# A new order for the first two chunks of a two-layer attention kernel on VectorE and ScalarE

**Profile.** The page is one execution under the profiler, slowest core; times in us unless marked ns, Lnnn a source line. Parts: engine busy times, 40 slices in busy tenths (PEclk is TensorE's granted clock), DMA queues, the critical chain, the costliest instruction groups (busy, mean ns, idle before and its releaser), DMA issues.

```text
span 1413.7 us, 25061 instructions
## 1 busy us (share of the span) xinstructions
PE 1301.9 (92%) x9490; PEld 931.3 (66%) x9490; DVE 1132.6 (80%) x2892; ACT 783.0 (55%) x1486; POOL 142.0 (10%) x153
## 2 busy tenths in 40 slices
PE   5999999879799999999999848898999999999988
PEld 2444444558677878777787635575777777686867
DVE  4899999778869686877868888668898888888775
ACT  4999889854465565656565463535353534444213
POOL 0000000111010101010102000010202111110100
PEclk9999999989999999999999979898999999999999
DMA  9333233530111110102030320000000000000000
GB/s 379 113 69 75 68 94 84 151 99 31 38 38 46 31 46 31 46 31 73 5 123 19 148 75 1 23 16 8 9 23 1 23 1 23 1 16 9 8 1 23
DMA packets 26533, 74.18 MB, mean 52 GB/s; under 512 B 3992, under 2 KB 5156, under 8 KB 25136
## 3 DMA queue, kind: packets, MB, share of 16 engines
q1 hardware_dynamic: 25840, 71.62, 16.3%
q10 hardware_dynamic: 576, 0.98, 0.2%
HBM read 49.52 MB, written 23.07 MB: 51 GB/s over the span
## 4 chain that ended last, share of the span: by engine, by line
PE 62%; DVE 30%; ACT 5%; issue 3%; DMA 1%; SPq 0%; ACTq 0%; DVEq 0%
PE psum L616 12%; PE psum L966 8%; PE psum L937 7%; PE psum L725 6%; DVE work L1818 4%; PE psum L664 4%; DVE ffn_mem L1935 4%; PE psum L980 3%; DVE work L1949 3%; PE psum L1005 3%; PE psum L883 2%; PE psum L629 2%; PE psum L674 2%; PE psum L960 1%; PE psum L650 1%
## 5 line engine op out<-in xcount | busy, mean ns | idle before, releaser
L616 PE MATMUL psum<-h_all,w_big 128*128 128x256 f32 x1024 | 243.5, 386 | 11.1 <-ACT work L1269 11.1
L616 PEld LDWEIGHTS psum<-h_all,w_big 128*128 128x128 f32 x1024 | 189.9, 192 | 49.8 <-issue 13.5
L1818 DVE SCALAR_TENSOR_TENSOR work<-work,taps 128x248 f32<-128x248 f32 (+30 forms) x558 | 149.5, 347 | 0.0
L570 PE MATMUL psum<-w_big,h_all 128*64 128x512 f32 x512 | 124.0, 606 | 0.0
L937 PE MATMUL psum<-work,w_big 128*128 128x256 f32 x512 | 120.7, 383 | 0.5 <-DVE gru_mem L2355 0.5
L725 PE MATMUL psum<-w_big,gru_mem 128*128 128x256 f32 x512 | 113.6, 379 | 0.5 <-ACT gru_mem L1311 0.5
L966 PE MATMUL psum<-w_big 128*128 128x256 f32 x448 | 107.3, 391 | 0.0
L937 PEld LDWEIGHTS psum<-work,w_big 128*128 128x128 f32 x512 | 96.1, 191 | 16.0 <-DVE gru_mem L2355 3.3
L725 PEld LDWEIGHTS psum<-w_big,gru_mem 128*128 128x128 f32 x512 | 96.9, 190 | 14.7 <-ACT gru_mem L1311 0.6
L966 PEld LDWEIGHTS psum<-w_big 128*128 128x128 f32 x448 | 85.1, 194 | 19.5 <-issue 7.7
L2353 DVE TENSOR_TENSOR gru_mem<-psum,trig 128x256 f32<-128x256 f32 x128 | 53.8, 421 | 47.6 <-PE psum L937 44.6
(11 more groups left out here) (325 smaller groups left out, 2580.9 us busy)
## 6 DMA issues: line engine op xcount, KB each, us to landing
value_rows<-w_emb SPq DMA_DIRECT2D x128, 128.0 KB, 2.3
work<-value_rows SPq DMA_DIRECT2D x16, 1024.0 KB, 5.8
w_big<-in_Wq SPq DMA_DIRECT2D x2, 2048.0 KB, 16.8
w_big<-in_Wo SPq DMA_DIRECT2D x2, 2048.0 KB, 21.7
out<-w_big SPq DMA_DIRECT2D x15, 256.0 KB, 2.0
x_res<-out SPq DMA_DIRECT2D x15, 256.0 KB, 2.7
w_big<-in_Wv SPq DMA_DIRECT2D x1, 2048.0 KB, 17.8
w_big<-in_Wk SPq DMA_DIRECT2D x1, 2048.0 KB, 23.7
```

The lines of the kernel that those rows point to most:

```text
L570: mm = pe.matmul(bank(4 + n)[j * B:(j + 1) * B, :], h_all[:, k, :, 2 * pair + j], w_big[:, 2, k * H * HD + n * 512:k * H * HD + (n + 1) * ...
L616: mm = pe.matmul(bank(n % 2)[:, o * TA:(o + 1) * TA], w_big[:, s, k * H * HD + at:k * H * HD + at + HD], h_all[:, k, bass.ds(i * BA, BA), ...
L1818: ins = dve.scalar_tensor_tensor(dst[:, :, lag:], src[:, :, :T - lag], tap, dst[:, :, lag:], ALU.mult, ALU.add)
```

**Timings so far.**

| what | value |
|---|---|
| median time, three runs | 1414.39 us |
| profiled execution: time, span in the trace | 1415.49 us, 1413.7 us |
| TensorE matmul busy | 1301.9 us (92%) |
| VectorE busy | 1132.6 us (80%) |
| ScalarE busy | 783.0 us (55%) |
| GpSimd busy | 142.0 us (10%) |
| chain that ended last | TensorE 62%, VectorE 30%, ScalarE 5% |
| granted clock of TensorE, mean | 0.975 |
| norms of one unit on VectorE (eleven operations, second unit of chunk 0) | 316.22 to 318.76 us |
| norms of the first unit of chunk 0 on GpSimd | 282.63 us, 5.98 us long |
| one ternary weight on VectorE (three operations, the first) | 338.69 to 342.41 us |
| last attention products of chunk 0, of chunk 1 | 331.91 us, 399.73 us |

**Reference program.**

```python
# x: (64, 32, 256); cond: (64, 256)
x = x + L0_attn(L0_gru(cond, x))          # 16 heads of 128, q and k normed per head, causal
x = x + L0_ffn(L0_conv(x, cond, b))       # ternary weights, activations rounded to 8 bits
x = x + L1_attn(L1_attn_with_adaln(x, cond))
x = x + L1_ffn(L1_conv(x, cond))          # weights rounded to 5 bits, the best of 16 scales per block

def weight_quant(w):                      # L0_ffn
    s = 1.0 / clip(mean(abs(w)), 1e-5)
    return clip(round(w * s), -1, 1) / s

def mse_quant_dequant(w):                 # L1_ffn, blocks of 64
    for s in linspace(0.4, 1.0, 16):
        scale = amax / 15 * s
        deq = clip(round(w / scale), -15, 15) * scale
        err = sum((deq - w) ** 2)         # keep the scale with the smallest err
```

**Modification.** It changes the order of calls in the instruction streams of layer 0. On VectorE, group 1 of the scale trials moves from ahead of chunk 0 to behind its first softmax, groups 2 and 3 to behind its second softmax; the ternary step is split in three, of which one stays at the end of chunk 0, one goes ahead of the second softmax of chunk 1, and one to the end of chunk 1, with the closing choice of scales behind it. The attention sums of chunk 1 go between the two halves of its first softmax. The norms of the first unit go from GpSimd to VectorE. ScalarE's copies of the projection tiles and squares in chunks 0 and 1 are reordered to suit. In every chunk up to the seventh, TensorE's second feed-forward product goes behind projection tile 7; it exists in chunks 2 to 6.

```diff
@@ -765,9 +765,9 @@
                     down_turn(c - 1, 1)
                 qk_tiles(i, 1, (6,))
                 square_sums(2 * i + 1, 2)
+                qk_tiles(i, 1, (7,))
                 if tail:
                     down(c - 1, 1)
-                qk_tiles(i, 1, (7,))
                 outputs(2 * i)
                 square_sums(2 * i + 1, 3)
                 if first:
@@ -1360,22 +1360,28 @@
                 if tail:
                     silu(c - 1, 2)
                 keep_qk(2 * i + 1, (1,))
+                if first:
+                    keep_qk(1, (2,))
+                    rest_squares(0)
+                    keep_qk(1, (3,))
                 if tail:
                     silu(c - 1, 3)
                 exps(2 * i)
-                if first:
-                    rest_squares(0)
                 if tail:
                     hidden_squares(c - 1, 1)
                     keep_hidden(c - 1, 0)
-                keep_qk(2 * i + 1, (2, 3))
-                if ffn:
+                if first:
+                    keep_qk(1, (4, 5))
+                elif not tail:
+                    keep_qk(2 * i + 1, (2,))
+                    keep_x1(c)
+                    keep_qk(2 * i + 1, (3,))
+                else:
+                    keep_qk(2 * i + 1, (2, 3))
                     keep_x1(c)
                 spread_probs(2 * i)
-                keep_qk(2 * i + 1, (4,))
-                if first:
-                    rest_squares(1)
-                keep_qk(2 * i + 1, (5,))
+                if not first:
+                    keep_qk(2 * i + 1, (4, 5))
                 if tail:
                     keep_hidden(c - 1, 1)
                 keep_qk(2 * i + 1, (6, 7))
@@ -1385,9 +1391,9 @@
                     act.wait_ge(wo_sum.sem, GA * i)
                 keep_outputs(2 * i, 0, range(PAIRS))
                 keep_sums(2 * i + 1)
+                keep_means(2 * i + 1)
                 if first:
-                    rest_squares(2)
-                keep_means(2 * i + 1)
+                    rest_squares(1)
                 keep_qk(2 * i + 2, (0,))
                 keep_qk(2 * i + 2, (1, 2, 3, 4))
                 if ffn:
@@ -1398,6 +1404,8 @@
                 keep_qk(2 * i + 2, (7,))
                 keep_outputs(2 * i + 1, 1, range(PAIRS))
                 keep_sums(2 * i + 2)
+                if first:
+                    rest_squares(2)
                 if ffn:
                     keep_yq(c)
 
@@ -1722,7 +1730,8 @@
                 pool.tensor_tensor(h_r, h_ms, minus_half[:, 0:1], ALU.pow).then_inc(hr_on.sem, 1)
 
             def chunk(i, tail, ffn):
-                head_rms(2 * i)
+                if not (isinstance(i, int) and i == 0):
+                    head_rms(2 * i)
                 if tail:
                     hidden_rms(i - 2, 0)
                     hidden_rms(i - 2, 1)
@@ -2013,20 +2022,22 @@
 
 
 
-            def ternary():
+            def ternary_start():
                 dve.wait_ge(raw_sum_all.sem, 1)
                 link(dve.tensor_scalar(cols[:, WM0:WM0 + 3], bank(7)[:, 0:3], 1.0 / (F * D), 1e-5, ALU.mult, ALU.max))
                 link(dve.reciprocal(cols[:, WM0 + 3:WM0 + 6], cols[:, WM0:WM0 + 3]))
-                for j, dst in enumerate((gate_q, up_q, down_q)):
-                    link(dve.tensor_scalar(raw[j], raw[j], cols[:, WM0 + 3 + j:WM0 + 4 + j], MAGIC, ALU.mult, ALU.add))
-                    link(dve.tensor_scalar(raw[j], raw[j], MAGIC, 1.0, ALU.subtract, ALU.min))
-                    ternary_on.raised_by(dve.tensor_scalar(dst.rearrange("p a b -> p (a b)"), raw[j], -1.0, None, ALU.max))
+
+            def ternary(j):
+                dst = (gate_q, up_q, down_q)[j]
+                link(dve.tensor_scalar(raw[j], raw[j], cols[:, WM0 + 3 + j:WM0 + 4 + j], MAGIC, ALU.mult, ALU.add))
+                link(dve.tensor_scalar(raw[j], raw[j], MAGIC, 1.0, ALU.subtract, ALU.min))
+                ternary_on.raised_by(dve.tensor_scalar(dst.rearrange("p a b -> p (a b)"), raw[j], -1.0, None, ALU.max))
 
 
             def head_rms(unit):
                 def hlink(ins):
                     if rms_step.n < rms_step.per_trip:
-                        link(ins, rms_step, unit // 2)
+                        link(ins, rms_step, (unit + 1) // 2)
                     else:
                         ins.then_inc(r_on.sem, 1)
 
@@ -2038,7 +2049,7 @@
                 def ulink(ins):
                     link(ins, soft_step, unit)
 
-                if unit % 2:
+                if unit % 2 or unit == 0:
                     head_rms(unit)
                 dve.wait_ge(s_sum.sem, unit * PAIRS + PAIRS)
                 dve.wait_ge(r_on.sem, unit + 1)
@@ -2156,19 +2167,21 @@
                     weigh(c - 1, 0)
                     quantise_hidden(c - 1, 0, tail_link)
                     hidden(c - 1, 1, (0,))
+                if ffn and not tail:
+                    rest_errors(3)
                 soft_in(2 * i)
+                if ffn and not tail:
+                    dve.wait_ge(x_in, 16 * c + 16)
+                    for g in range(GA):
+                        add_attention(c, g)
                 if tail:
                     hidden(c - 1, 1, (1,))
                     weigh(c - 1, 1)
                 soft_out(2 * i)
                 if first:
                     rest_errors(0)
-                    rest_group(2)
-                    rest_errors(1)
-                elif not tail:
-                    rest_errors(3)
-                    rest_out()
-                if ffn:
+                    rest_group(1)
+                if tail:
                     dve.wait_ge(x_in, 16 * c + 16)
                     for g in range(GA):
                         add_attention(c, g)
@@ -2182,16 +2195,25 @@
                 if tail:
                     add_ffn(c - 1, 1)
                 conv1(range(16, T))
+                if ffn and not tail:
+                    ternary(0)
                 soft_in(2 * i + 1)
+                if first:
+                    rest_errors(1)
                 soft_out(2 * i + 1)
                 if first:
+                    rest_group(2)
+                    rest_group(3)
+                    ternary_start()
+                    ternary(2)
+                    films()
                     rest_errors(2)
-                    rest_group(3)
-                    ternary()
-                    films()
                 if ffn:
                     quantise_y(c, flink)
                     ffn_step.end_trip()
+                if ffn and not tail:
+                    ternary(1)
+                    rest_out()
 
             def last_chunk(i):
                 c = i - 1
@@ -2510,7 +2532,6 @@
             for part in range(5):
                 piece_out(PIECES - 1, part)
             rest_group(0)
-            rest_group(1)
             for i in range(NA - 1):
                 chunk(i)
             last_chunk(NA - 1)
```

**Estimate beforehand.** TensorE was taken to bound the kernel where the change acts. Gains of 10.4 and 8.5 us, less give-back, left 15.5; with 3.1 that made 18.6 us, 1395.8 us; predicted 1396, 8 in 10 between 1391.5 and 1402.

**Outcome.** Change in run time: -1.5%.

The changed kernel takes 1392.38 us (median of four runs, 1390.61 to 1399.04) against 1414.47 us of the kernel before (1413.69 to 1416.43): a ratio of 0.985, with a 95% interval of 0.9833 to 0.9867, or 22.1 us less. The profiled execution took 1392.67 us, its span is 1390.9 us.

A forecast was written before the change was run, and what follows sets the result against it.

The forecast's parts named there:

- The first wait goes, worth 10.4 us: Chunk 0, TensorE: the 9.66 us wait shrinks to about 1.2 us and 3.78 us of matmuls to 1.99; gain about 10.4 us.
- ScalarE's tile copy was stuck behind the exponential: First wait: ScalarE's projection tile copy stood in order behind the first exponential, itself held 9.22 us by VectorE.
- The second wait goes, worth 8.5 us: TensorE's 7.53 us wait for attention sums behind leftover trials goes, with about 1 us of slow matmuls; gain 8.5 us.
- Part is given back at the end of chunk 1, 1.8 and 1.5 us: End of chunk 1: the ternary step before a softmax costs about 1.8 us; the next, behind quantised rows, holds TensorE 1.5 us.
- The product behind tile 7 saves 0.63 us in each of five chunks, 3.1 us: TensorE: moving the second product behind the last tile saves 0.63 us in each of five chunks, 3.1 us.
- The sum of 18.6 us: Whole kernel: 15.5 us left after the give-back, plus 3.1 us from the second product, giving 1395.8 us.
- The way to be slower: VectorE limits both chunks, keeping TensorE waiting over 20 us in new places, about 1418 us; chance of slower 0.03.

**Why the prediction was nearly right, and what it left out.**

The forecast was 1396 us, with 1391.5 to 1402 as its range; 1392.38 us was measured, less than 1 us from the lower end of that range. The main cause of the outcome is that TensorE no longer waits behind work on the other two engines that it does not need yet. Chunk 0 gained 10.91 us and chunk 1 5.29 us net; moving the second product gave 3.45 us; the stretch where layer 0 ends and layer 1 begins, which the change does not touch, gave 2.67 us, and that is the term which the sum did not have.

- *The first wait goes, worth 10.4 us.* Right; 10.91 us measured. The wait of 9.66 us fell to 0.98 us, where 1.2 us had been forecast, at the tile that was named. The prediction called for both the new order on ScalarE and the earlier softmax on VectorE, and both were needed: with ScalarE's exponential put back ahead of its copies chunk 0 lengthened by 5.89 us, and with the trials put back ahead of VectorE's softmax and the norms on GpSimd by 4.24 us. The terms as the prediction writes them, 9.66 less 1.2 and then 3.78 less 1.99, make 10.25 us and not 10.4. The 0.66 us more that were measured are 0.22 of a shorter wait and 0.44 of clock: besides the tile, the square sums behind the wait, 1.08 us long against 0.64, also ran near the lower clock before (0.53 of full speed), and the sum counted only the tile.
- *ScalarE's tile copy was stuck behind the exponential.* Right. Before, tile 2 was done on TensorE near 284.7 us (two tiles from 281.07 on took 3.62 us) and copied at 295.73, behind an exponential that VectorE had not yet fed. The Trainium skill, PSUM — Partial Sum Buffer, section "Engine vs sequencer instructions", calls the queues of ScalarE and VectorE strict FIFO. The trace agrees: with the exponential put first again, ScalarE was idle for 6.46 us ahead of it, and the tile, finished after the first half microsecond of that, waited.
- *The second wait goes, worth 8.5 us.* Right: the sums were ready 3.2 us early, and 5.29 us net plus the 3.46 us of new waits make 8.75 us. With the sums put back behind the leftover scale choice, TensorE waited 5.23 us for them again and chunk 1 took 5.90 us longer. That VectorE had started the chunk earlier did not suffice.
- *Part is given back at the end of chunk 1, 1.8 and 1.5 us.* Right in size: 1.52 and 0.34 us around the last softmax, 1.60 us for the ternary weights, 3.46 us in all against 3.3. The 1.8 does not follow from the two figures that the prediction gives for it, as 3.7 us of ternary work less a lead of 0.7 us make 3.0. The trace shows what took up much of the rest: before, that softmax had stood 2.47 us waiting for its exponential, after only 0.69 us. The reason is sharper than the prediction put it: after the change VectorE sets the end of chunk 1. It has work from the convolution's start at 350.44 us to the last ternary operation at 388.98, and when that start moved by 5.84 us, with the sums put back, the chunk took 5.90 us longer.
- *The product behind tile 7 saves 0.63 us in each of five chunks, 3.1 us.* Right in kind, slightly small: 0.69 us each. Put back ahead of tile 7 it cost 3.46 us.
- *The sum of 18.6 us.* Short by 3.5 us against the medians. The three stretches that the change touches gave 19.65 us against the 18.6 forecast. The term that failed is the one for all that lies behind them, which the sum put at nothing without a reason. The stretch from the turn of layer 0's last convolution output to the first masked scores of layer 1 took 29.70 us instead of 32.37, with a granted clock of 1.00 instead of 0.89; second traces of the two kernels gave 29.70 and 32.43. Before, the matmuls behind a wait of 2.28 us ran at a granted clock of 0.50, which is 1.2 GHz, and a group of four of them took 1.91 us. After, their counterparts behind a wait of 2.29 us ran at 1.00, which is 2.4 GHz, and that group took 1.03 us. The start of the stretch differs in the same way, 3.08 us for four matmuls before and 1.88 us after. The Trainium skill, TensorE: Matmul & The Clock Gate, section "What's actually happening", has the clock at 1.2 GHz when the engine has been idle and 2.4 GHz when it is busy; these rows show both levels. Why waits of the same length count differently in the two kernels is open: of the four partly undone kernels two had the short stretch (29.70 us) and two a longer one (31.40 and 32.45 us), and no one part of the change was shown to carry it. That the result stayed inside the range in spite of this term owes something to the width of the range.
- *The way to be slower,* VectorE as the limit through both chunks and over 20 us of new waits, came true only at the end of chunk 1, for 3.46 us. In chunk 0 VectorE was idle for 2.58 us ahead of the second unit's norms, so it had room there.

**What to carry to other kernels.**

When an engine idles while a finished input lies in front of it, look at what stands next in its order: putting the copy that the bottleneck needs ahead of an operation that still waits was worth 5.89 us here, and feeding that operation sooner 4.24 us, each with the other in place. Work that nothing needs yet belongs behind the last point that the bottleneck waits for, and moved work has to be placed against a new deadline: here the ternary weights, put off into chunk 1, gave back 3.46 us by the waits in the trace (no run moved them alone). A wait can also cost matmuls at the lower clock behind it, so price both: here a wait of 3.65 us in place of 0.98 cost 4.24 us and not 2.67.

**What the runs showed of the hardware that was not expected.**

The granted clock of a stretch that a change does not touch can differ between two kernels in each trace taken of them: 0.89 in both traces of the kernel before, 1.00 in both of the changed one, for 2.7 us in 30. It is not the only one: with VectorE's start of chunk 0 put back alone, the stretch from layer 1's first masked scores to the end took 530.83 us instead of 526.93, with the same code there and a granted clock of 0.97 instead of 0.98. The four runs of the changed kernel also spread more (1390.61 to 1399.04 us, the others within 2.1 us of the fastest) than the four of the kernel before (1413.69 to 1416.43 us); the granted clock was 0.984 in the fastest and 0.977 in the slowest. What a wait costs in clock was seen at both levels for waits of the same length, so a gain of a few microseconds in a late stretch should not be credited to an edit unless a second trace and a partly undone kernel agree.
